# Paired experts with two layers issued during routing, and a state loop with its product in PSUM and its decay in SBUF

**Profiler page.** How to read it: one execution, slowest core, us unless ns; L and a number is a source line. 1 busy time by engine, 2 the same in 40 slices (tenths; PEclk the granted TensorE clock), 3 DMA queues, 4 the chain that set the end, 5 groups by cost and what they waited for, 6 DMA issues and landing times. The chain is left out here.

```text
span 622.0 us, 6930 instructions
## 1 busy us (share of the span) xinstructions
PE 529.7 (85%) x2142; PEld 286.2 (46%) x2150; DVE 336.7 (54%) x481; ACT 319.9 (51%) x507; POOL 130.4 (21%) x93
## 2 busy tenths in 40 slices
PE   4998899999999898969999898587775777799796
PEld 2355665663665663435655454232222222356551
DVE  0064541415345634562623377899996999646434
ACT  1184765662353874704144489345552555277573
POOL 0001000000000056000000001446663666300056
PEclk9999868999999999988799998879997999997899
DMA  8900000000000000002000100000000000000000
GB/s 302 417 5 2 1 1 0 1 1 2 1 1 1 1 0 2 0 1 90 1 0 0 33 36 0 0 1 0 0 1 0 0 0 0 0 0 2 0 13 24
DMA packets 2981, 14.57 MB, mean 23 GB/s; under 512 B 576, under 2 KB 1216, under 8 KB 2056
## 3 DMA queue, kind: packets, MB, share of 16 engines
q1 hardware_dynamic: 2556, 14.13, 5.9%
q10 hardware_dynamic: 396, 0.07, 0.1%
HBM read 13.68 MB, written 0.52 MB: 23 GB/s over the span
## 5 line engine op out<-in xcount | busy, mean ns | idle before, releaser
L1598 POOL TENSOR_TENSOR a3pr<-a3hst,a3cs 128x1024 f32<-128x1024 f32 x32 | 75.4, 2356 | 56.8 <-DVE a3hst L1677 56.8
L1677 DVE TENSOR_TENSOR_SCAN a3hst<-psum,a3h,a3dbx 128x1024 f32<-128x1024 f32 x32 | 75.2, 2350 | 9.7 <-DVE a3dbx L1673 9.2
L185 PE MATMUL psum<-small 128*128 128x342 f32 x204 | 70.5, 497 | 0.0
L1547 ACT ACTIVATE psum<-a3dt,a3an 128x1024 f32<-128x1024 f32 x32 | 35.8, 1118 | 55.2 <-DVE a3hst L1677 55.1
L1434 PE MATMUL psum<-a3pr,small 128*128 128x512 f32 x128 | 60.3, 593 | 3.4 <-POOL a3pr L1598 3.4
L185 PEld LDWEIGHTS psum<-small 128*128 128x128 f32 x204 | 42.1, 211 | 25.5 <-issue 9.9
L770 ACT ACTIVATE f0hs<-psum,f0slab 128x684 f32<-128x684 f32 x48 | 37.6, 828 | 24.7 <-PE psum L674 24.7
L674 PE MATMUL psum<-f0xsplit,f0wsplit 128*128 128x342 f32 x192 | 40.7, 360 | 3.6 <-ACT f0hs L770 2.7
L1673 DVE TENSOR_TENSOR a3dbx<-a3u,psum 128x1024 f32<-128x1024 f32 x32 | 38.3, 1197 | 4.9 <-remote 4.2
L674 PEld LDWEIGHTS psum<-f0xsplit,f0wsplit 128*128 128x128 f32 x192 | 33.3, 210 | 15.0 <-issue 11.6
L195 ACT ACT_TABLE_LOAD x12 | 15.4, 1283 | 46.8 <-PEq L904 14.1
(11 more groups left out here) (359 smaller groups left out, 932.3 us busy)
## 6 DMA issues: line engine op xcount, KB each, us to landing
xt<-x_dram SPq DMA_DIRECT2D x2, 1152.0 KB, 8.3
f0slab<-f_slab_dram SPq DMA_DIRECT2D x1, 1804.0 KB, 17.9
xt<-x_dram SPq DMA_DIRECT2D x2, 896.0 KB, 12.3
f2slab<-f_slab_dram SPq DMA_DIRECT2D x1, 1350.0 KB, 6.4
f1slab<-f_slab_dram SPq DMA_DIRECT2D x1, 1032.0 KB, 23.1
f3slab<-f_slab_dram SPq DMA_DIRECT2D x1, 1032.0 KB, 25.1
a3sel<-selbc_dram SPq DMA_DIRECT2D x1, 1024.0 KB, 4.9
small<-small_dram SPq DMA_DIRECT2D x1, 786.5 KB, 19.4
```

What stands on the lines that cost most here:

```text
L185: chip.nc.tensor.matmul(bank[:, 0:CH], chip.w("ident"), chip.small[:, 0:CH], start=True, stop=True, skip_group_check=True)
L1547: nc.scalar.activation(da_at, dt[:, b, 1:NTOK], ACT.Exp, scale=an[:, bass.ds(2 * i + k, 1)]).then_inc(s["da"], 1)
L1598: nc.gpsimd.tensor_tensor(pr[:, k], hst[:, k], cs[:, k], ALU.mult).then_inc(s["prod"], 1)
L1677: nc.vector.tensor_tensor_scan(hst[:, k], da_at, dbx[:, k], h0[:, b, bass.ds(2 * i + k, 1)], ALU.mult, ALU.add).then_inc(s["scan"], 1)
```

**Timings so far.**

| what | value |
|---|---|
| time, median of 3 runs | 621.86 us (621.58 to 623.2) |
| the profiled execution's own time | 623.74 us |
| its span | 622.0 us |
| PE busy, share of the span | 529.7 us (85%) |
| DVE busy | 336.7 us (54%) |
| ACT busy | 319.9 us (51%) |
| POOL busy | 130.4 us (21%) |
| mean granted TensorE clock | 0.94 |

**Reference program.**

```python
def _L2_ffn_ref(features, ...):                  # E, D, H, TOP_K = 6, 64, 64, 2
    rh = relu(features @ router_w1 + router_b1)
    expert_logits = softmax(rh @ router_w2 + router_b2)
    top_w, top_i = top_k(expert_logits, 2)
    routing_weights = softmax(top_w)
    h1 = relu(einsum('bsd,edh->bseh', features, expert_w1) + expert_b1)
    h2 = relu(einsum('bseh,ehf->bsef', h1, expert_w2) + expert_b2)
    expert_out = einsum('bsef,efo->bseo', h2, expert_w3) + expert_b3
    sel = take_along_axis(expert_out, top_i[:, :, :, None], axis=2)
    return sum(sel * routing_weights[..., None], axis=2)

def _mamba(x, ...):                              # 128 inner features, 16 states
    ...
    dA = exp(dt[..., None] * A)
    dBx = dt[..., None] * Bm[:, :, None, :] * xc[..., None]
    def step(h, inp):
        dA_t, dBx_t, c_t = inp
        h = dA_t * h + dBx_t
        return h, einsum('bds,bs->bd', h, c_t)
    ...

h = h + _L2_ffn_ref(_layernorm(h), ...)
h = h + _L3_attn_ref(_layernorm(h), ...)
h = h + _L3_ffn_ref(_layernorm(h), ...)
```

**Patch.** In `experts3` each unit now is a pair of experts for one chunk, and the sequences go apart: for each of them a matmul takes the 64 feature rows of one sequence to the 128 hidden rows of two experts. That makes 9 units of two matmuls a layer, with ReLUs and gate products of 684 columns. The first two layers of all units are issued ahead of the routing's transposes, in place of the fillers, and their results are kept in SBUF; after routing only the spread gates, the gate products and the third layer are left. The third layer writes 64 columns for each sequence. The slab is loaded in the stage before (`scan_attention`) and GpSimd lays the weights out. The residual is added chunk by chunk. The routing weights come from an Exp and a reciprocal in place of two Sigmoids, in the last block too. In the state loop the product `u*B` is written back onto B's banks in PSUM, of which there are two pairs now, and the decay goes to SBUF, with two buffers. In the diff, runs of deleted lines in `experts3` (shown above) are cut.

```diff
@@ -528,8 +529,11 @@
         nc.vector.tensor_tensor(r["gap"][:, :], dd[:, 0:2 * NT], w1[:, :], ALU.mult).then_inc(s["gap"], 1)
     else:
         nc.vector.tensor_copy(r["gap"][:, :], dd[:, 0:2 * NT]).then_inc(s["gap"], 1)
-    v.wait_ge(s["weights"], 2)
-    steps.settle(v, nc.vector.tensor_tensor(o1[:, :, :], o1[:, :, :], over_experts(r["s1"]), ALU.mult))
+    v.wait_ge(s["weights"], 1)
+    steps.settle(v, nc.vector.tensor_scalar(r["gap"][:, :], r["s2"][:, :], 1.0, None, ALU.add))
+    steps.settle(v, nc.vector.reciprocal(r["s1"][:, :], r["gap"][:, :]))
+    steps.mark(nc.vector.tensor_tensor(o1[:, :, :], o1[:, :, :], over_experts(r["s1"]), ALU.mult))
+    steps.settle(v, nc.vector.tensor_tensor(r["s2"][:, :], r["s2"][:, :], r["s1"][:, :], ALU.mult))
     steps.settle(v, nc.vector.tensor_tensor(o2[:, :, :], o2[:, :, :], over_experts(r["s2"]), ALU.mult))
     steps.settle(v, nc.vector.tensor_tensor(o1[:, :, :], o1[:, :, :], o2[:, :, :], ALU.add))
@@ -545,19 +549,21 @@
     return 1
-def route_scalar(chip, r, kind, s):
+def route_probs(chip, r, kind, s):
     nc, act = chip.nc, chip.nc.scalar
-    if kind in ("switch", "probs"):
-        act.wait_ge(s["d"], 1)
-        nc.scalar.activation(r["ex"][:, :, :], r["d"][:, :, :], ACT.Exp).then_inc(s["exp"], 1)
+    act.wait_ge(s["d"], 1)
+    nc.scalar.activation(r["ex"][:, :, :], r["d"][:, :, :], ACT.Exp).then_inc(s["exp"], 1)
     if kind == "probs":
         act.wait_ge(s["d"], 2)
         nc.scalar.activation(r["dd"][:, 2 * NT:4 * NT], r["dd"][:, 2 * NT:4 * NT], ACT.Exp).then_inc(s["exp"], 1)
-    if kind in ("probs", "logits"):
-        act.wait_ge(s["gap"], 1)
-        nc.scalar.activation(r["s1"][:, :], r["gap"][:, :], ACT.Sigmoid, scale=-1.0).then_inc(s["weights"], 1)
-        nc.scalar.activation(r["s2"][:, :], r["gap"][:, :], ACT.Sigmoid).then_inc(s["weights"], 1)
+def route_weights(chip, r, s):
+    nc, act = chip.nc, chip.nc.scalar
+    act.wait_ge(s["gap"], 1)
+    nc.scalar.activation(r["s2"][:, :], r["gap"][:, :], ACT.Exp).then_inc(s["weights"], 1)
 def route_tiles(chip, sb, name, n_e, n_rows):
@@ -759,8 +764,6 @@
             high(0)
             if kind == "mask":
                 load_functions(nc, GELU)
-            if kind == "logits":
-                load_functions(nc, SIGMOID)
             def hidden_act(n):
                 q, c, e, h = unit(n)
@@ -782,8 +785,10 @@
                                      ).then_inc(s["const_sb"], 1)
             for n in range(early):
-                if n == ROUTED_AFTER[kind]:
-                    route_scalar(chip, r, kind, s)
+                if n == ROUTED_AFTER[kind] and switch:
+                    route_probs(chip, r, kind, s)
+                if n == ROUTED_AFTER[kind] and kind == "logits":
+                    route_weights(chip, r, s)
                 if n in (2, 4):
                     high(n // 2)
                 if switch and n == early - 4:
@@ -1045,6 +1050,10 @@
                                                 "rstd", "h", "step"))
         block = ctx.enter_context(nc.Block())
         pa, pb, pc = chip.pa, chip.pb, chip.pc
+
+        @block.sync
+        def _(sp):
+            sp.dma_start(deep.slabs[:, :], deep.dram).then_inc(deep.loaded, 16)
         @block.tensor
         def _(pe):
@@ -1148,31 +1157,61 @@
             nc.vector.tensor_tensor(chip.h[:, 0:NTOK], chip.h[:, 0:NTOK], o[:, 0:NTOK], ALU.add).then_inc(s_h, 1)
...
+class DeepWeights:
+    def __init__(self, chip, ctx, slab):
+        def sb(nm, shape, dt=F32):
+            return ctx.enter_context(chip.nc.sbuf_tensor(nm, shape, dt))
+        self.dram = slab
+        self.slabs = sb("f2slab", [128, DEEP * SLAB3])
+        self.w1 = sb("f2first_w", [128, DEEP // 2, 2, 64])
+        self.sel = sb("f2sel", [6 * DEEP, DEEP // 2, NB, 2, 64], BF16)
+        self.w2 = sb("f2mid_w", [128, DEEP // 2, 128])
+        self.w3 = sb("f2third_w", [128, DEEP // 2, 64])
+        self.bias = sb("f2bias", [128, DEEP // 2, 2])
+        self.loaded = chip.sem("f2_slab_loaded")
+    def columns(self, rows, odd, first, n):
+        pairs = self.slabs[rows, :].rearrange("p (q k w) -> p q k w", k=2, w=SLAB3)
+        return pairs[:, :, odd, first:first + n]
+    def both(self, rows, first, n):
+        return self.slabs[rows, :].rearrange("p (q k w) -> p q k w", k=2, w=SLAB3)[:, :, :, first:first + n]
+    def both_sel(self, b):
+        pairs = self.slabs[0:6 * DEEP, :].bitcast(BF16).rearrange("p (q k w) -> p q k w", k=2, w=2 * SLAB3)
+        return pairs[:, :, :, 2 * 386 + 64 * b:2 * 386 + 64 * b + 64]
+def experts3(chip, deep):
     nc = chip.nc
     k_ln = chip.next_norm()
...
+    name, n_e = "f2", DEEP
     e2, k_rows = 2 * n_e, 3 * 2 * n_e
...
+    n_p = n_e // 2
+    n_units = NCH * n_p
     with ExitStack() as ctx:
         def sb(nm, shape, dt=F32):
             return ctx.enter_context(nc.sbuf_tensor(nm, shape, dt))
...
         rh = sb("f2rh", [64, TP])
...
+        h1 = sb("f2h1", [128, 2, NB, CH])
+        h2 = sb("f2h2", [128, n_units, NB, CH])
+        hg = sb("f2hg", [128, 2, NB, CH])
         r = route_tiles(chip, sb, name, n_e, k_rows)
         s = {x: chip.stage_sem(name + "_" + x) for x in
...
+             ("router", "router_sb", "logits", "d", "exp", "gap", "weights", "gates", "rows", "rows_sb", "rows16_sb",
+              "first", "first_act", "mid", "mid_act", "spread", "gated", "third", "done", "step", "w1", "w2", "w3", "sel")}
         block = ctx.enter_context(nc.Block())
         pa, pb, pc = chip.pa, chip.pb, chip.pc
...
+        first_bank = [chip.psum[:, 4:6], chip.psum[:, 2:4]]
+        mid_bank = [chip.psum[:, 0:2], chip.psum[:, 6:8]]
+        gate_bank = [chip.psum[:, 6:8], chip.psum[:, 4:6]]
         @block.tensor
         def _(pe):
@@ -1181,73 +1220,93 @@
             for c in range(NCH):
                 pe.wait_ge(chip.ln_out, NCH * k_ln + c + 1)
                 nc.tensor.matmul(pa[0:64, c, 0:CH], chip.w("f2_rw1"), chunk(chip.xl, c), start=True, stop=True).then_inc(s["router"], 1)
+            pe.wait_ge(s["w1"], 2)
+            def first(u):
+                c, p = divmod(u, n_p)
+                if u >= 2:
+                    pe.wait_ge(s["first_act"], u - 1)
+                for b in range(NB):
+                    half = slice(64 * b, 64 * b + 64)
+                    nc.tensor.matmul(first_bank[u % 2][:, b, 0:CH], deep.w1[half, p].rearrange("p k n -> p (k n)"),
+                                     chunk(chip.xl[half, :], c), start=True, stop=True).then_inc(s["first"], 1)
+            def mid(u):
+                c, p = divmod(u, n_p)
+                if u == 0:
+                    pe.wait_ge(s["w2"], 4)
+                if u == 1:
+                    pe.wait_ge(s["step"], 1)
+                pe.wait_ge(s["first_act"], u + 1)
+                if u >= 2:
+                    pe.wait_ge(s["mid_act"], u - 1)
+                for b in range(NB):
+                    last = nc.tensor.matmul(mid_bank[u % 2][:, b, 0:CH], deep.w2[:, p, :], h1[:, u % 2, b, :],
+                                            start=True, stop=True)
+                last.then_inc(s["mid"], 1)
+            def spread(u):
+                c, p = divmod(u, n_p)
+                if u >= 2:
+                    pe.wait_ge(s["gated"], u - 1)
+                if u == 0:
+                    pe.wait_ge(s["mid_act"], n_units - 1)
+                if p == 0:
+                    pe.wait_ge(s["rows16_sb"], NCH if u == 1 else c + 1)
+                if u == 1:
+                    pe.wait_ge(s["rows_sb"], NCH)
+                for b in range(NB):
+                    last = nc.tensor.matmul(gate_bank[u % 2][:, b, 0:CH], deep.sel[:, p, b].rearrange("p k n -> p (k n)"),
+                                            chunk(r["rows16"][0:k_rows], c), start=True, stop=True)
+                last.then_inc(s["spread"], 1)
+            def third_bias(c):
+                pe.wait_ge(s["rows_sb"], c + 1)
+                nc.tensor.matmul(pa[:, c, 0:CH], chip.w("f2_b2", rows=k_rows), chunk(r["rows"], c),
+                                 start=True, stop=False, skip_group_check=True)
+            def third(u):
+                c, p = divmod(u, n_p)
+                pe.wait_ge(s["gated"], u + 1)
+                for b in range(NB):
+                    last = nc.tensor.matmul(pa[64 * b:64 * b + 64, c, 0:CH], deep.w3[:, p, :], hg[:, u % 2, b, :],
+                                            start=False, stop=False, skip_group_check=True)
+                last.then_inc(s["third"], 1)
+            first(0)
             pe.wait_ge(s["router_sb"], NCH)
             for j in range(NT):
                 last = nc.tensor.matmul(pc[0:TT, 1, e2 * j:e2 * j + e2], rh[:, TT * j:TT * j + TT],
                                         chip.w("f2_gate", rows=64), start=True, stop=True)
             last.then_inc(s["logits"], 1)
...
+            first(1)
+            for u in range(n_units - 1):
+                mid(u)
+                if u + 2 < n_units:
+                    first(u + 2)
```

(144 more changed lines are left out.)

10 lines of the change are left out of this document (removed).

**Effect.** New time over old: 0.9577, so faster.

The changed kernel takes 595.22 us (median; 592.3 to 598.35) against 621.72 us for the kernel before in the same comparison: 0.9577 of it, with a 95% interval of 0.9534 to 0.9619. That is 26.5 us less, where 20 had been forecast.

The account below looks back on a forecast made before the run. The prediction took TensorE and its round trips to ScalarE and VectorE to bound the expert loop, and VectorE the state loop. From 621.9 us it took 15 for the experts and 5 for the state loop: 602 us, range 594 to 611.

Parts of the forecast that it names:

- The expert stage: Three-layer experts, logits to end: 39 to 45 us against 57.7, so 13 to 19 saved; 15 taken.
- Second layer: Expert stage: 18 matmuls keep the price of 0.71 us each, 12.8 us.
- First layer on 64 rows: Expert stage: 6.4 us if row halves overlap as column halves do, 12.8 us if not.
- the hedge between the two cases: Expert stage, first layer: 6.4 or 12.8 us left open; 15 us taken from a saving of 13 to 19.
- Third layer into 64 columns: Expert stage: matmuls overlap in pairs, 18 at 0.36 us each, 6.4 us.
- Everything else: Expert stage: spreads, transposes, biases, filling and the residual, estimated at some 13 us.
- The state loop: Decay made a state ahead gives back 0.18 us in 32 states, 5.8 us; 5 taken.
- The rival for the other side: State loop: PSUM-to-PSUM multiply takes a second 1.2 us pass per state, 38 us more, about 645 us; chance slower 0.03.
- Exp in place of Sigmoid: Routing weights: the Sigmoid's removal was counted as worth nothing.

**Why the forecast's direction was right and its size too small.**

**The main cause** of the 26.5 us (595.2 in place of 621.7) is that two of the three expert layers now run during the routing. There TensorE used to multiply fillers while small VectorE operations chose the experts. With the layers moved back behind the routing, the fillers in their old place and all else as changed, the stage went from 49.4 to 64.7 us and the kernel from 595.22 to 613.95 us. So 15.3 of the stage's 19.1 us are the overlap with routing, and 3.8 the pairing and the rest of the new stage. Those 3.8 us are net of a loss: the third layer of that run was granted 0.53 of the clock, where the loop of the kernel before had 1.00. With the cost of the half clock given below, 7.1 us, the new tiling would be worth some 11 us at the full clock; that is an estimate that no run shows.

**The expert stage: forecast 15 us, measured 18.3 to 19.1.** The forecast gave 39 to 45 us from the logits to the end of the stage; it took 39.4, against 57.7 before. (The 19.1 us are between the stage's two ends, the 18.3 from the logits on.) Its prices, per term:
- Second layer, 18 matmuls at 0.71 us: 12.8 forecast, 12.7 busy. Right.
- First layer on 64 rows: 6.4 if row halves overlap, 12.8 if not; 7.8 busy. They do overlap: four passes took 0.84 us, four of the full-height layer beside it 1.42. The step that failed is the hedge between the two cases: with the overlap the forecast's own sum gave 39 us and some 19 saved, but it took 15, so the hedge cost some 4 us of the forecast gain. The Trainium skill, TensorE: Matmul & The Clock Gate, Part 3 on packing small matmuls, says that matmuls placed on different tiles of the array can run concurrently; the two durations agree.
- Third layer into 64 columns: 6.4 forecast, 11.7 busy. This term was undersized. Pairs overlapped as forecast (0.80 us for four passes at first), but TensorE's granted clock fell to 0.50, 1.2 GHz, some 6 us after the transposes of the gates began, and stayed there to the stage's end, so the unit took 1.41 us for the same passes.
- Everything else was put at 13 us, an estimate. With 32.2 us for the three layers, some 7 to 8 us are left in 39.4 (one first layer runs ahead of the logits). The excess here hid the clock's cost there: that the sum came out near 39 is luck, two errors of some 5 us that cancel.

**The clock's cost is shown without an edit to this stage.** In the run that kept the state loop's product in SBUF, the expert stage had the same code, but the clock stayed at 1.00, the third layer was busy 7.2 us and not 11.7, and the stage took 42.2 us. So the half clock costs 7.1 us where it occurs, in three of the four profiles with this code. In those three the next stage began at the half clock as well (granted 0.57 or 0.58 in its first 3.5 us) and reached its first scan after 51.5 us; where it began at 1.00, that took 50.1 to 50.5. What decides the clock is open.

**The state loop: forecast 5 us, measured 5.3 to 5.6.** The forecast was that the scan waited for its decay and not, as the trace's label has it, for the multiply before it: 0.32 us behind the multiply in a late state, 0.14 in the first one, whose decay was ready. After the change the gap is 0.13 us, scans start every 3.60 us in place of 3.78, and the loop from first to last scan takes 120.0 us in place of 125.3. When the exponential alone was made to wait for the scan of the state before, the gap went to 0.34 and the loop to 126.1. So the early decay is the whole gain, and the second pair of banks for B brings nothing by itself. With the old loop put back the loop took 125.6 us and the kernel 600.7, 5.5 more. The stage that holds the loop gave only 4.3 us, since it began at the half clock, as said above, and started the loop 1.0 us later.

**The rival for the other side, that a multiply that reads and writes PSUM takes a second pass, is refuted:** it took 1.21 us in place of 1.20.

**What the forecast did not see** is why the product must lie in PSUM. It counted that as a cost. With the decay in SBUF and the product there too, the scan took 3.41 us (median) in place of 2.35 and the loop 151.2, more than the old loop. A VectorE operation with two operands in SBUF waited there until GpSimd's multiply of two SBUF operands had ended; the two scans without such a multiply beside them took 2.35. The Trainium skill, SBUF — State Buffer, section SBUF: two separate sides, calls the port pair that the two engines share an exclusive lock: whoever comes second waits for the whole instruction. The trace agrees: one scan ended 2.14 us after GpSimd was done, a little under its own length of 2.35. So the swap of places (decay to SBUF, product to PSUM) is one unit: it frees two banks, lets the decay have two buffers, and leaves the scan one operand on either side.

**The rest of the error: about 3 us** (26.5 less the 19.1 and 4.3 that the two changed stages gave). The forecast held all other stages still. In the profiles the switch experts, not edited, took 103.9 us before and 100.1 after, with a mean granted clock of 0.92 and 0.95; the four other kernels had 100.8 to 101.0 there. Whether the kernel before is always slower in that stage cannot be told from its one profile. When the experiments were run its median was 619.4 us and not 621.7, so some of the 26.5 us is spread between executions. Exp in place of Sigmoid brought nothing to see: the last stage took 60.6 us before, and 59.9 to 62.6 in the five kernels with it.

**What to carry to other kernels.**

Where a stage must first decide what it will need, issue the work that does not depend on the decision in place of fillers: 15.3 us here. A better tiling counts only as far as the clock holds: its net worth here was 3.8 us, in a profile whose third layer ran at about half clock. Where a wait is named after an operation that ended well before the next one starts, look for a second releaser that ended closer: here ScalarE, and one more buffer gave 0.18 us a state. And before moving an operand from PSUM to SBUF to get that buffer, count the SBUF operands of the VectorE operation against what GpSimd does at that time, and move the other operand out if both would lie there.

**What the runs showed of the hardware that was not expected.**

The same instructions, after the same busy time in the stretches just before, got two clocks. In the changed kernel TensorE was busy 2.00, 1.47 and 2.00 us in the 2 us stretches from 307, 309 and 311 us (transposes, the last second layer, spreads, the first third layers), and its clock fell from 1.00 to 0.50 at about 313. In the run with the product in SBUF the matching stretches were busy 2.00, 1.47 and 2.00 us as well, and the clock stayed at 1.00 to the end of the stage. The stretches around the fall, first in the changed kernel and then in that run:
```profile
311.00:313.00 2.00, 2.00 (x12) 0.66 (x12) 1.32 (x3) 0.00 (x0) 0.00 (x0) 0.98 0.00 0
313.00:315.00 2.00, 2.00 (x8) 0.42 (x6) 0.97 (x2) 0.00 (x0) 0.00 (x0) 0.50 0.00 0
```
```profile
315.50:317.50 2.00, 2.00 (x12) 0.66 (x12) 1.32 (x3) 0.00 (x0) 0.00 (x0) 1.00 0.00 0
317.50:319.50 2.00, 2.00 (x13) 0.67 (x10) 1.59 (x2) 0.00 (x0) 0.00 (x0) 1.00 0.00 0
```
The same code thus cost 7.1 us more in one execution than in another. The stage before does not tell them apart: its granted clock was 0.87 in the changed kernel and 0.79 in the run that kept the clock, but also 0.79 in the run with the layers behind the routing, whose third layer fell to 0.53.

A VectorE operation that waits for GpSimd's SBUF access shows no idle time. Its own record is stretched (3.41 us for 2.35), so the list of waits does not name it, and only the duration beside the same operation elsewhere tells.
